# A language-model tower on one core: chunk-state prefix sums on ScalarE and GpSimd, PSUM banks by a table, and a new instruction order

## The edit

The chunk states are copied out of PSUM by one ScalarE instruction for all three chunks, and GpSimd makes the two additions in place in SBUF; VectorE's copy and additions go. Each job of the ring now names its bank in a fifth field, and its predecessor is the job before it with the same bank. The order of the instructions changes on all four engines; no matmul or transpose is added or removed.

```diff
-def ring_jobs():
...
+JOBS = [
+    ("v_ready", 2, 4, 0, 3),
+    ("k_t_ready", 0, 6, 0, 2),
+    ("k_t_ready", 1, 6, 0, 5),
+    ("v_ready", 3, 4, 0, 3),
+    ("rotary_products", 4, 12, 0, 4),
+    ("rotary_products", 5, 12, 0, 0),
+    ("gate_ready", 0, 3, 0, 3),
+    ("chunk_states_ready", 0, 3, 0, 1),
+    ("probs_ready", 0, 6, 0, 5),
+    ("probs_ready", 1, 6, 0, 2),
+    ("x2_t_ready", 0, 2, BACK, 0),
+    ("x2_t_ready", 1, 2, BACK, 4),
+    ("state_ready", 0, 3, 0, 1),
+    ("rotary_products", 6, 12, 0, 2),
+    ("rotary_products", 7, 12, 0, 5),
+    ("att_ready", 0, 3, 0, 1),
+    ("chunk_states_ready", 1, 3, 0, 4),
+    ("hidden_ready", 0, 6, BACK, 0),
+    ("hidden_ready", 1, 6, BACK, 2),
+    ("gn_steps", 0, 18, 0, 1),
+    ("rotary_products", 8, 12, 0, 3),
...
+    ("att_ready", 2, 3, 0, 3),
+    ("gn_steps", 12, 18, 0, 0),
+    ("v_ready", 0, 4, NEXT, 5),
+    ("v_ready", 1, 4, NEXT, 0),
+]
...
 def user_before(i, q):
-    turn = 0
+    turn, mine = 0, JOBS[q][4]
     while True:
-        q -= RING
+        q -= 1
         if q < 0:
             q += len(JOBS)
             turn -= 1
-        name, index, count, of = JOBS[q]
-        if name is None:
+        name, index, count, of, where = JOBS[q]
+        if where != mine:
             continue
         sequence = i + turn + of
         if isinstance(i, int):
             if not 0 <= sequence < B:
                 continue
         return name, sequence * count + index + 1
+assert all(next(JOBS[q][3] for q in reversed(range(len(JOBS))) if JOBS[q][4] == k) != BACK for k in range(RING))
...
+            def state_sums(i, p):
+                pool.wait_ge(s_raw, NP * i + p + 1)
+                for c in range(1, NT - 1):
+                    if c > 1:
+                        pool.wait_ge(s_sum, 6 * i + 2 * p + c - 1)
+                    nc.gpsimd.tensor_tensor(sums[:, p % 2, c, :], sums[:, p % 2, c, :], sums[:, p % 2, c - 1, :], ALU.add)\
+                        .then_inc(s_sum, 1)
...
                 if has_back:
                     rsqrt_ln2(b)
+                state_sums(i, 0)
                 rotate(i, 1, 0)
                 rotate(i, 1, 1)
                 if has_next:
                     pool.wait_ge(s_ln1, 4 * (i + 1))
                     gather(i + 1)
+                state_sums(i, 1)
                 rotate(i, 1, 2)
                 rotate(i, 1, 3)
+                rsqrt_gn(i, 0)
                 rotate(i, 2, 0)
-                rsqrt_gn(i, 0)
                 rotate(i, 2, 1)
                 if has_next:
                     rsqrt_ln1(i + 1)
                 rotate(i, 2, 2)
                 rotate(i, 2, 3)
+                state_sums(i, 2)
                 rsqrt_gn(i, 1)
                 if has_next:
                     rotate(i + 1, 0, 0)
                     rotate(i + 1, 0, 1)
+                rsqrt_gn(i, 2)
+                if has_next:
                     rotate(i + 1, 0, 2)
                     rotate(i + 1, 0, 3)
-                rsqrt_gn(i, 2)
...
+            def chunk_states_evac(i, p):
+                if p == 2:
+                    act.wait_ge(s_sumT, NP * i + 1)
+                elif later(i):
+                    act.wait_ge(s_sumT, NP * i - (0 if p == 0 else 1))
+                act.wait_ge(s_kv, NP * i + p + 1)
+                nc.scalar.activation(sums[:, p % 2, :, :].rearrange("p c f -> p (c f)"),
+                                     bank_of("chunk_states_ready", p)[:, 0:(NT - 1) * P], ACT.Copy).then_inc(s_raw, 1)
...
             def body(i, has_back, has_next):
                 b = i - 1
                 keep_embeddings(i)
+                if has_back:
+                    h2_class_rows(b)
                 v_evac(i, 2)
                 v_evac(i, 3)
-                if has_back:
-                    h2_class_rows(b)
                 keys_evac(i, 0)
                 if has_back:
-                    x2_norm(b)
+                    x2_norm(b, (0, 1))
+                chunk_states_evac(i, 0)
+                if has_back:
+                    x2_norm(b, (2, 3))
                 gate_tanh(i, 0)
+                if has_back:
+                    x2_evac(b)
                 state_evac(i, 0)
-                if has_back:
-                    x2_evac(b)
                 swap_halves(i, 1, 0)
+                swap_halves(i, 1, 1)
                 att_evac(i, 0)
-                swap_halves(i, 1, 1)
+                chunk_states_evac(i, 1)
                 if has_back:
                     gelu(b, 0)
                     gelu(b, 1)
                 gate_tanh(i, 1)
                 keys_evac(i, 1)
+                if has_back:
+                    gelu(b, 2)
                 state_evac(i, 1)
-                if has_back:
-                    gelu(b, 2)
+                gn_apply(i, 0)
                 if has_back:
                     gelu(b, 3)
                 if has_next:
                     emb_evac(i + 1)
-                gn_apply(i, 0)
-                gate_tanh(i, 2)
                 if has_back:
                     gelu(b, 4)
                 swap_halves(i, 2, 0)
+                gate_tanh(i, 2)
                 att_evac(i, 1)
                 swap_halves(i, 2, 1)
                 if has_back:
                     gelu(b, 5)
                 if has_next:
                     norm_evac(i + 1)
+                chunk_states_evac(i, 2)
                 keys_evac(i, 2)
                 state_evac(i, 2)
-                gn_apply(i, 1)
                 if has_next:
                     swap_halves(i + 1, 0, 0)
                     swap_halves(i + 1, 0, 1)
+                gn_apply(i, 1)
                 att_evac(i, 2)
                 if has_next:
                     v_evac(i + 1, 0)
-                if has_next:
                     v_evac(i + 1, 1)
...
-                o = take(pe, i, "state_sums", 3 * p + 2)
+                o = take(pe, i, "chunk_states_ready", p)
...
-                pe.wait_ge(s_sum, 9 * i + 3 * p + 3)
+                pe.wait_ge(s_sum, 6 * i + 2 * p + 2)
...
                 project_v(i, 2)
+                turn_keys(i, 0)
                 project_v(i, 3)
                 project(i, 1, 0)
-                turn_keys(i, 0)
                 project(i, 1, 1)
+                project_gate(i, 0)
                 key_values(i, 0)
                 scores(i, 0, 0)
                 scores(i, 0, 1)
-                project_gate(i, 0)
+                if has_back:
+                    turn_x2(b)
                 turn_states(i, 0)
-                if has_back:
-                    turn_x2(b)
                 project(i, 1, 2)
                 project(i, 1, 3)
                 outputs(i, 0)
                 key_values(i, 1)
                 if has_back:
                     hidden(b, 0)
+                    hidden(b, 1)
+                gn_moments(i, 0)
                 project(i, 2, 0)
-                if has_back:
-                    hidden(b, 1)
                 project_gate(i, 1)
                 turn_keys(i, 1)
                 turn_states(i, 1)
-                gn_moments(i, 0)
                 if has_back:
                     hidden(b, 2)
+                    hidden(b, 3)
                 project(i, 2, 1)
-                if has_back:
-                    hidden(b, 3)
                 if has_next:
                     turn_embeddings(i + 1)
                 scores(i, 1, 0)
                 scores(i, 1, 1)
+                if has_back:
+                    hidden(b, 4)
+                if has_next:
+                    gram_products(i + 1)
+                project(i, 2, 2)
                 project_gate(i, 2)
-                if has_next:
-                    gram_products(i + 1)
-                if has_back:
-                    hidden(b, 4)
-                project(i, 2, 2)
-                project(i, 2, 3)
                 outputs(i, 1)
                 key_values(i, 2)
+                project(i, 2, 3)
                 if has_back:
                     hidden(b, 5)
                 if has_next:
                     turn_norm(i + 1)
                 if has_back:
                     second_layer(b, 0)
+                if has_next:
+                    project(i + 1, 0, 0, NEXT)
+                gn_moments(i, 1)
+                if has_next:
+                    project(i + 1, 0, 1, NEXT)
+                turn_keys(i, 2)
                 if has_back:
                     second_layer(b, 1)
-                gn_moments(i, 1)
-                if has_next:
-                    project(i + 1, 0, 0, NEXT)
-                turn_keys(i, 2)
                 turn_states(i, 2)
-                if has_next:
-                    project(i + 1, 0, 1, NEXT)
                 scores(i, 2, 0)
+                if has_next:
+                    project(i + 1, 0, 2, NEXT)
                 scores(i, 2, 1)
-                residual(i, 0)
-                if has_next:
-                    project(i + 1, 0, 2, NEXT)
+                if has_next:
                     project(i + 1, 0, 3, NEXT)
                 if has_back:
```

(143 more changed lines are left out.)

## What the kernel has to compute

```python
h = embed_table[ids] @ proj_up.T                         # 32 x 512 x 192
x = layernorm(h)
Q, K = xpos(x @ Wq, +1), xpos(x @ Wk, -1)                # rotary products with decay
scores = Q @ K.T * 128 ** -0.5 * decay_mask              # per head, causal, no softmax
out = scores @ (x @ Wv)
normed = groupnorm(out) * gn_weight + gn_bias            # mean and variance over (64, T) of a head
h = h + (normed * silu(x @ Wg)) @ Wo
x2 = layernorm(h)
patch = gelu(x2[:, 6:] @ fc1.T + fc1_b) @ fc2.T + fc2_b
h = h + concat(routed(x2[:, :6]), patch)
```

## Where the time went without the edit

| what | value |
|---|---|
| time, median of 3 runs | 1669.41 us (1668.98 to 1673.03) |
| the profiled execution: its time, its span | 1669.97 us, 1668.1 us |
| TensorE busy | 1607.0 us (96%) |
| TensorE weight loads (overlapping) | 1447.9 us (87%) |
| VectorE busy | 1360.9 us (82%) |
| ScalarE busy | 883.0 us (53%) |
| GpSimd busy | 736.9 us (44%) |
| chain that ended last | TensorE 85%, VectorE 8%, issue 3%, ScalarE 3%, DMA 1% |

### One profiled run, no edit

The page is one execution under the profiler, slowest core; times in us unless marked ns, Lnnn a source line. Parts: engine busy times, 40 slices in busy tenths (PEclk is TensorE's granted clock), DMA queues, the critical chain, the costliest instruction groups (busy, mean ns, idle before and its releaser), DMA issues.

```text
span 1668.1 us, 38471 instructions
## 1 busy us (share of the span) xinstructions
PE 1607.0 (96%) x12676; PEld 1447.9 (87%) x12676; DVE 1360.9 (82%) x3105; ACT 883.0 (53%) x1618; POOL 736.9 (44%) x678
## 2 busy tenths in 40 slices
PE   6799999999999999999999999999999999999988
PEld 3689998888999888999988899988889998889877
DVE  2888888888888888888888888888888888888852
ACT  3455555555555555555565555556555555555533
POOL 1544445444444544444454444444444444444310
PEclk9899999999999999999999999999999999999999
DMA  8000000000000000000000000000000000000042
GB/s 224 4 5 13 12 10 8 13 8 13 13 11 11 8 13 8 13 13 10 12 8 9 12 13 13 10 13 8 8 13 13 13 10 8 13 8 13 10 131 80
DMA packets 45092, 34.40 MB, mean 21 GB/s; under 512 B 10320, under 2 KB 40976, under 8 KB 44880
## 3 DMA queue, kind: packets, MB, share of 16 engines
q1 hardware_dynamic: 40976, 29.94, 6.5%
q0 software_dynamic: 4096, 4.20, 1.4%
HBM read 21.24 MB, written 12.88 MB: 20 GB/s over the span
## 4 chain that ended last, share of the span: by engine, by line
PE 85%; DVE 8%; issue 3%; ACT 3%; DMA 1%; POOL 0%; ACTq 0%; DVEq 0%; POOLq 0%
PE resid L959 15%; PE ring L895 11%; PE resid L926 7%; PE ring L947 6%; PE ring L907 6%; PE ring L911 4%; PE ring L949 4%; PE ring L864 4%; PE ring L876 3%; PE ring L831 3%; PE ring L832 3%; PE ring L827 3%; PE ring L828 2%; PE ring L937 2%; DVE rot_c L1201 2%
## 5 line engine op out<-in xcount | busy, mean ns | idle before, releaser
L514 POOL TENSOR_TENSOR q_t<-rot_c,rot_s 128x512 f32<-128x512 f32 x192 | 245.1, 1277 | 273.6 <-DVE rot_s L1202 270.1
L514 POOL TENSOR_TENSOR kr<-rot_c,rot_s 128x512 f32<-128x512 f32 x192 | 243.9, 1277 | 229.3 <-DVE rot_s L1197 229.3
L959 PE MATMUL resid<-fc,hid 128*128 128x192 f32 x1536 | 271.1, 329 | 0.0
L959 PEld LDWEIGHTS resid<-fc,hid 128*128 128x128 f32 x1536 | 249.4, 190 | 8.1 <-issue 5.3
L674 ACT ACTIVATE hid<-ring,fc_b 128x512 f32<-128x512 f32 x192 | 132.1, 688 | 149.5 <-PE ring L949 146.0
L895 PE MATMUL ring<-q_t,k_t 128*128 128x128 f32 x1536 | 190.5, 277 | 0.0
L895 PEld LDWEIGHTS ring<-q_t,k_t 128*128 128x128 f32 x1536 | 179.3, 192 | 5.8 <-issue 5.5
L614 ACT ACTIVATE k_t<-ring 128x512 f32<-128x512 f32 x192 | 104.5, 598 | 146.8 <-PE ring L864 146.8
L947 PE MATMUL ring<-x_t,fc_hi 128*128 128x512 f32 x576 | 177.6, 417 | 1.4 <-DVE x_t L1292 1.4
L596 ACT ACTIVATE v<-ring 128x384 f32<-128x384 f32 x128 | 59.4, 490 | 189.0 <-PE ring L839 189.0
L1202 DVE TENSOR_TENSOR rot_s<-rot_s,sin_q 128x512 f32<-128x512 f32 x192 | 153.6, 800 | 0.0
(11 more groups left out here) (157 smaller groups left out, 3490.3 us busy)
## 6 DMA issues: line engine op xcount, KB each, us to landing
out<-res SPq DMA_DIRECT2D x32, 192.0 KB, 2.0
out<-res SPq DMA_DIRECT2D x32, 96.0 KB
out<-res SPq DMA_DIRECT2D x32, 91.5 KB
emb<-in_table,ids POOLq DMA_INDIRECT x128
sin_q<-in_sin_t SPq DMA_DIRECT2D x6, 256.0 KB, 7.1
sin_k<-in_sin_t SPq DMA_DIRECT2D x3, 512.0 KB, 6.8
sin_k<-in_ain_t SPq DMA_DIRECT2D x4, 384.0 KB, 5.1
sin_q<-in_ain_t SPq DMA_DIRECT2D x4, 384.0 KB, 6.7
```

The source lines that it names most:

```text
L514: nc.gpsimd.tensor_tensor(o, rot_c[:, n % 3, :], rot_s[:, n % 3, :], ALU.add).then_inc(s_rot, 1)
L959: last = mm(hb[t // 2][:, (t % 2) * D:(t % 2 + 1) * D], hid[:, m, t * P:(t + 1) * P], fc2[:, m, :], start=False, stop=m == NF - 1, skip_gr ...
```

## On the chip

The edit cost 2.4% of the run time.

| kernel | median | ratio to the kernel before, 95% interval |
|---|---|---|
| before | 1669.2 us | 1 |
| changed | 1710.17 us (1708.83 to 1710.86) | 1.0245 (1.023 to 1.0259) |

The changed kernel is 41 us slower. The page of its profiled execution (1710.74 us) shows the same granted clock (0.991 in both profiled executions), and TensorE busy for 1615.5 us against 1607.0 before; the other 32 us of a span longer by 40.8 us are TensorE's idle time.

What follows compares the result with a forecast made beforehand. The prediction took TensorE to bound the loop, busy 48.39 of 49 us. 1669.4 less the 20 us bank wait gives about 1650; 3 to 6 us for pair 0's later state led to 1655 us, range 1648 to 1672.

Steps and rivals of the forecast that it cites:

- the room on GpSimd: GpSimd, busy 22.95 us of a 49 us period, was said to have room for two adds of 0.3 to 0.6 us each.
- The premise that only TensorE's waits could pay or cost: In the loop, every matmul and transpose stays in place, so only TensorE's waits were said to change the time.
- The saving: At the small head-mean matmul, the PSUM bank wait of 0.65 us per sequence, 20.0 us in all, should go.
- The later state of pair 0: Evacuation behind two copies (1.22 us) makes the state ready 0.1 to 0.2 us after TensorE reaches pair 0's outputs, 3 to 6 us.
- The way to a loss that the prediction named: Copy, adds and evacuation make TensorE wait about 1 us per sequence at transposed states or outputs: 1679 us; slower had 0.15.
- the estimate of 0.3 to 0.6: On GpSimd, each of the two adds of the chunk sums was put at 0.3 to 0.6 us.

## Afterwards

### Why the prediction was wrong

It said 1655 us (1648 to 1672), faster with a chance of 0.66; the changed kernel took 1710.17 us, 2.45% slower.

- **Main cause.** The new order of GpSimd puts a small instruction of the group norm of pair 2, the variance raised to the power -0.5, ahead of two query rotations instead of behind them. VectorE's next two instructions, the factors `gn_a` and `gn_ma` of one element per partition, then run while GpSimd makes those rotations, and took 1.24 and 1.20 us instead of 0.16 each. The gating of pair 2 came 2.1 us later, and TensorE waited for it at the output projection, 0.97 us in each of 30 sequences. With only that line moved back, the kernel took 1672.7 us, which gives back 37.5 of the 41 us lost. With the line left where the change put it, and the rotations made to wait for VectorE, it took 1673.7 us. With that line alone moved in the kernel before, it took 1731.2 us instead of 1667.9.
- **The step that failed** is the room on GpSimd. The prediction counted GpSimd's busy time, 23 us of a period of 49, took that as room, and asked of GpSimd's new order only whether the sums would come in time. What GpSimd's instructions cost those that VectorE runs beside them was put at nothing, without a reason; it measured 29.0 us of TensorE's waits and 37.5 us of the time. The premise that only TensorE's waits could pay or cost, as no matmul was added, missed too: TensorE's busy time rose by 8.5 us. The trace of the kernel before already had the effect, on a step for which ScalarE waited (1.32 us) but TensorE did not: with `gn_a` and `gn_ma` done, a rotation caught the third factor instruction, `gn_c`.

In the timeline of the kernel before, 819 to 821 us:

```profile
819.19 1.26 POOL L514 TENSOR_TENSOR kr<-rot_c,rot_s 128x512 f32<-128x512 f32 x1 [1.32 <-DVE rot_s L1197]
819.24 1.23 DVE L1266 SCALAR_TENSOR_TENSOR gn_c<-gn_b,gn_ma 128x1 f32<-128x1 f32 x1
...
820.50 0.81 ACT L644 ACTIVATE att<-att,gn_c,gn_a 128x512 f32<-128x512 f32 x1 [1.32 <-DVE gn_c L1266]
```

- **The saving was there.** The 20.0 us that the small head-mean matmul had waited for its PSUM bank went as predicted. No run separates how much of that the table of banks did and how much the new order.
- **The later state of pair 0**, whose evacuation on ScalarE now stands behind two copies, was put at 0.1 to 0.2 us per sequence, 3 to 6 us; TensorE's wait for it measured 6.8 us (0.22 each).
- **A wait that was not foreseen**: ScalarE's new order has the affine step (scale and shift) of the group norm of pair 0 ahead of a GELU, and TensorE waits 12.1 us for the bank that this GELU reads. With that GELU and the evacuation of the transposed embeddings put ahead of the affine step again, in the kernel that already had GpSimd's line back, the time went from 1672.7 to 1660.6 us.
- **The way to a loss that the prediction named**, that the chain of ScalarE copy, GpSimd adds and evacuation is late, did not happen: TensorE waited for the GpSimd sums twice in the program, 3.6 us in all. One add took 0.52 us on the mean, inside the estimate of 0.3 to 0.6, and the copy 0.49 us.

The terms account for the result: 29.0 + 12.1 + 6.8 us of new waits, less the 20.0 us saved, is 27.9; TensorE's busy time rose by 8.5 us; the other 4.4 us of a span longer by 40.8 us lie in waits that come once or twice in the program, among them the 3.6 us for the GpSimd sums.

### What to carry to other kernels

When instructions are reordered on GpSimd, list what VectorE runs at the same time, and ask of each long GpSimd instruction whether a step of a tight chain on VectorE falls beside it; here a 0.16 us step was held for almost the whole of the other's 1.3 us. The cheap repair is order, or a wait that keeps the long instruction off until the short chain is through. An engine's busy share does not tell this: look in the trace of the kernel before for instructions whose mean is several times their minimum (`gn_c` had a mean of 0.50 us and a minimum of 0.16).

Nor did the work that was moved from VectorE to ScalarE and GpSimd leave VectorE with that much more time. The copies and additions of the sums had taken 27.2 + 55.9 us of VectorE. In the changed kernel with GpSimd's line and the GELU put back (1660.6 us), which has them on ScalarE and GpSimd, VectorE is busy for 1364.9 us against 1360.9 us before. Its instructions that were held for longer fill the gap, above all `gn_a` with 80.7 us against 15.0.

### What the runs showed of the hardware

In these traces, a VectorE instruction with two operands in SBUF that started while a GpSimd addition with both operands in SBUF was under way ended only after that addition had ended. In the changed kernel, 884 to 887 us, one product reads PSUM and SBUF (L1255), and the next reads SBUF twice (L1256):

```profile
884.35 0.68 DVE L1255 TENSOR_TENSOR rot_c<-ring,cos_q 128x512 f32<-128x512 f32 x1
884.51 1.28 POOL L550 TENSOR_TENSOR q_t<-rot_c,rot_s 128x512 f32<-128x512 f32 x1 [3.97 <-DVE rot_s L1256]
884.95 1.39 DVE L1256 TENSOR_TENSOR rot_s<-rot_s,sin_q 128x512 f32<-128x512 f32 x1
```

The first took its usual 0.68 us beside the rotation, which ended at 885.79; the second took 1.39 us instead of 0.68 and ended at 886.34. The Trainium skill's page "SBUF — State Buffer", section "Who interferes with whom", says that a VectorE instruction with two SBUF inputs contends with a GpSimd instruction that reads SBUF, since its second input comes through the shared read interface. The trace agrees, with 1.24 against 0.16 us for `gn_a`.

A recurring wait of TensorE cost more than its idle time: with 29.0 us of wait gone, when GpSimd's line was moved back, the time fell by 37.5 us, and with 53.0 us of wait added, when that line was moved in the kernel before, it rose by 63 us. In the first case most of the difference stands in the busy time of the matmuls that had waited, which fell by 8.0 us, about 0.27 us for each of 30 waits. In the second TensorE's busy time rose by 7.8 us, and only 3.2 us of it stand in those matmuls. Why TensorE's busy time moves with its waits was not tested.
